# Three scan inputs of batch 1 built in token layout and transposed, pair 9's rows issued ahead of a sum, and two weighted products cut in halves

**Profiler page.** How to read it: one execution, slowest core, us unless ns; L and a number is a source line. 1 busy time by engine, 2 the same in 40 slices (tenths; PEclk the granted TensorE clock), 3 DMA queues, 4 the chain that set the end, 5 groups by cost and what they waited for, 6 DMA issues and landing times. The chain is left out here.

```text
span 199.2 us, 3709 instructions
## 1 busy us (share of the span) xinstructions
PE 178.0 (89%) x1192; PEld 149.1 (75%) x1192; DVE 134.2 (67%) x312; ACT 118.1 (59%) x281; POOL 108.1 (54%) x142
## 2 busy tenths in 40 slices
PE   6898978992994789799989999999989999999992
PEld 4675844741461354499979998999988999999992
DVE  2677999999799979997655627462376664333333
ACT  2619896999435373546767477677455554555530
POOL 4513046789985976797574266444455444444400
PEclk9999999999699589999999999999999999999999
DMA  5960599996760000000000000000000000000000
GB/s 148 330 202 0 126 402 328 330 322 189 195 232 0 0 0 0 0 0 3 2 0 3 2 0 3 0 0 3 0 2 3 0 2 3 26 2 3 0 0 26
DMA packets 7233, 14.38 MB, mean 72 GB/s; under 512 B 512, under 2 KB 3112, under 8 KB 6960
## 3 DMA queue, kind: packets, MB, share of 16 engines
q1 hardware_dynamic: 7216, 14.17, 22.7%
HBM read 13.88 MB, written 0.29 MB: 71 GB/s over the span
## 5 line engine op out<-in xcount | busy, mean ns | idle before, releaser
L964 DVE SCALAR_TENSOR_TENSOR acc<-dbx_ps,comb,acc 128x128 f32<-128x128 f32 x96 | 29.0, 344 | 30.9 <-PE dbx_ps L1252 30.5
L352 POOL TENSOR_TENSOR hc<-hs,cb 128x1024 f32<-128x1024 f32 x15 | 35.3, 2357 | 15.8 <-DVE hs L808 9.8
L1224 PE MATMUL bc_ps<-x_hi,w_hi 128*128 128x256 f32 x128 | 41.6, 325 | 0.8 <-DVE dbx_ps L798 0.8
L648 ACT ACTIVATE hid<-bc_ps,par 128x256 f32<-128x256 f32 x64 | 26.8, 471 | 22.0 <-PE bc_ps L1226 21.9
L370 POOL TENSOR_TENSOR w_lo<-w1b,w_hi 128x256 fp32r<-128x256 f32 x32 | 23.5, 736 | 27.3 <-ACT w_hi L640 27.1
L808 DVE TENSOR_TENSOR_SCAN hs<-da,dbx_ps 128x1024 f32<-128x1024 f32 x16 | 36.4, 2277 | 0.2
L1226 PE MATMUL bc_ps<-x_hi,w_lo 128*128 128x256 f32 x128 | 36.0, 282 | 0.0
L1225 PE MATMUL bc_ps<-x_lo,w_hi 128*128 128x256 f32 x128 | 35.8, 280 | 0.0
L1252 PE MATMUL dbx_ps<-w2b,hid 128*128 128x128 f32 (+1 forms) x256 | 33.9, 276 | 0.8 <-DVE acc L964 0.8
L1252 PE MATMUL dbx_ps<-w2a,hid 128*128 128x128 f32 x256 | 34.1, 276 | 0.4 <-ACT hid L648 0.2
L651 ACT ACTIVATE hid<-bc_ps 128x512 f32<-128x512 f32 x32 | 19.1, 597 | 24.0 <-PE bc_ps L1226 23.8
(11 more groups left out here) (183 smaller groups left out, 224.8 us busy)
## 6 DMA issues: line engine op xcount, KB each, us to landing
w1a<-w_in SPq DMA_DIRECT2D x2, 1024.0 KB, 9.3
cb<-c_rows SPq DMA_DIRECT2D x2, 1024.0 KB, 6.3
w1b<-w_in SPq DMA_DIRECT2D x2, 1024.0 KB, 13.9
cb<-c_rows SPq DMA_DIRECT2D x2, 768.0 KB, 5.5
cb<-taps_in SPq DMA_DIRECT2D x1, 512.0 KB, 5.4
cb<-c_rows SPq DMA_DIRECT2D x2, 256.0 KB, 4.0
par<-packed_in SPq DMA_DIRECT2D x1, 473.0 KB, 3.7
x_cm<-x_in SPq DMA_DIRECT2D x2, 128.0 KB, 2.3
```

Of the source, the lines that this page charges most:

```text
L352: nc.gpsimd.tensor_tensor(hc[p][:], hs[p][:], cb[:, k].rearrange("p i (o t) -> p i o t", o=1).to_broadcast([128, PAIR, DC, T]), ALU.mult). ...
L648: ins = nc.scalar.activation(hid[p][:, c, :], h_ps[p][:, T * c:T * (c + 1)], ACT.Gelu, bias=par[:, bass.ds(u * UC + at, 1)])
L964: nc.vector.scalar_tensor_tensor(acc[k][:, t, :], o_ps[:, w // span % RING, 128 * t:128 * (t + 1)], comb[layer][b][:, t, bass.ds(u, 1)], a ...
L1224: nc.tensor.matmul(h_ps[p][:, T * c:T * (c + 1)], w1_hi[w][:, at], x_hi[b][:], start=True, stop=False)
```

**Timings so far.**

| | before |
|---|---|
| median of 3 runs | 201.72 us (201.49 to 202.03) |
| the profiled execution | 200.95 us, its span 199.2 us |
| PE busy | 178.0 us (89%) |
| DVE busy | 134.2 us (67%) |
| ACT busy | 118.1 us (59%) |
| POOL busy | 108.1 us (54%) |
| 16 scans (DVE, line 808) | 36.4 us, 2277 ns each |
| 15 products dt\*x\*B (DVE, line 798) | 18.4 us, 1224 ns each |
| 15 weighted products (POOL, line 352) | 35.3 us, 2357 ns each |
| 64 decays (ACT, line 571) | 26.4 us, 494 ns each |
| TensorE's granted clock, whole span | 0.974 of full speed |

**Task.**

```python
dt = jax.nn.softplus(dt @ dt_proj_w.T + dt_proj_b)
A = -jnp.exp(A_log)
def step(h, inp):
    dt_t, B_t, C_t, x_t = inp
    dA = jnp.exp(dt_t[..., None] * A)
    h = dA * h + (dt_t * x_t)[..., None] * B_t[:, None, :]
    y = jnp.einsum('bdn,bn->bd', h, C_t)
    return (h, y)
...
y = ys.transpose(1, 0, 2) + xc * D
y = y * jax.nn.silu(z)
out = y @ out_proj_w.T
```

**Patch.** Pairs 11, 13 and 15 (`TURNED`) no longer use spread rows and VectorE. TensorE transposes batch 1's `dtx` to token layout once (`turn`), ScalarE copies it to SBUF and makes the products there with B as its per-partition scale (`token_products`), and TensorE transposes each back into the scan's input bank (`turned_product`). `made(m)` counts the pairs before m that VectorE still makes. Pair 9's rows come ahead of the sum of pair 5, and GpSimd's weighted products of pairs 9 and 10 are cut in two with a reciprocal root between the halves. The last decays, `logit_max` and `softmax_e` change places in the plan, and four scratch tiles of the two batches become shared.

```diff
@@ -64,6 +64,7 @@
 ACC = TT * UNITS
 SPAN = (UNITS // EXPERTS[0], UNITS // EXPERTS[1])
 C_PARTS = ((0, 1), (1, 4), (4, NP))
+TURNED = (NP + 3, NP + 5, NP + 7)
 
 
 COLS = {}
...
@@ -131,15 +132,17 @@
         sz = sb("sz", [128, DC, NB, T])
         b_tok = sb("b_tok", [128, NB, TT, NS])
         c_row = sb("c_row", [NS, NB, T])
-        dt_a = per_batch("dt_a", [128, DC, T])
-        dt_e = per_batch("dt_e", [128, DC, T])
-        dt_l = per_batch("dt_l", [128, DC, T])
-        dt_q = per_batch("dt_q", [128, DC, T])
+        dt_a = [sb("dt_a", [128, DC, T])] * NB
+        dt_e = [sb("dt_e", [128, DC, T])] * NB
+        dt_l = [sb("dt_l", [128, DC, T])] * NB
+        dt_q = [sb("dt_q", [128, DC, T])] * NB
         dt = sb("dt", [128, DC, NB, T])
         dtx = per_batch("dtx", [128, DC, T])
         da = [sb(f"da_{p}", [128, PAIR, DC, T]) for p in range(AHEAD)]
         hs = [sb(f"hs_{p}", [128, PAIR, DC, T]) for p in range(RING)]
         cb = sb("cb", [128, NP, PAIR, T])
+        dtx_tok = xs_b[:].rearrange("p (t c) d -> p t (c d)", t=TT)
+        dbx_tok = [sb(f"dbx_tok_{p}", [128, PAIR, TT, DI]) for p in range(RING)]
         taps_sb = cb[:, NP - DC:NP].rearrange("p c i t -> p c (i t)")
         hc = [sb(f"hc_{p}", [128, PAIR, DC, T]) for p in range(RING)]
         yz = dtx
@@ -214,10 +217,10 @@
 
 
 
-        before_states = {1: ["gate_out", "out_proj"], 2: ["skip_scale"], 3: ["inner_norm", "root_5"], 4: ["logits"], 5: ["softmax_e"],
+        before_states = {1: ["gate_out", "out_proj"], 2: ["skip_scale"], 3: ["inner_norm", "root_5"], 4: ["logits"], 5: ["logit_max"],
                          6: ["lead", "gates_t", "lead_1"]}
         after_states = {1: ["out_norm", "root_3"], 2: ["skip_norm", "skip_stats", "root_4"], 3: ["inner_scale", "to_channel"],
-                        4: ["expert_in", "logit_max"], 5: ["exp_logits", "gates"], 6: ["gates_tc"], 7: ["start_sum", "own_part"]}
+                        4: ["expert_in"], 5: ["exp_logits", "last_tokens", "softmax_e", "gates"], 6: ["gates_tc"], 7: ["start_sum", "own_part"]}
         routed = [["to_channel"], ["expert_in"], ["logits", "logit_max"], ["softmax"], ["gates"]]
         in_experts = [[], [], [], ["gate_out"], ["out_proj", "out_norm"], ["root_3", "skip_norm", "skip_stats"],
                       ["root_4", "inner_norm"], ["root_5"], ["inner_scale"]] + routed + [["gates_t", "gates_tc"],
@@ -233,6 +236,10 @@
                 plan += [(name, layer, b) for name in (groups[k] if k < len(groups) else [])]
             return plan + ([(*work, singles, end)] if singles < end else [])
 
+
+        def made(m):
+
+            return m - sum(p < m for p in TURNED)
 
         plan = [("constants",), ("x_stats", 0), ("x_stats", 1), ("x_norm", 0), ("rows_out",),
                 ("inner_x", 0), ("taps", 0, 0), ("in_proj", 0), ("taps", 0, 1), ("taps", 1), ("x_norm", 1), ("conv", 0), ("conv", 1), ("v", 0),
@@ -251,6 +258,8 @@
                 plan += [("stage_lo", 1), ("stage_lo", 2)]
             if k == 1:
                 plan += [("stage_lo", 3)]
+            if k in (0, 1):
+                plan += [("tokens", TURNED[k])]
             if k == NP - 1:
                 plan += [("experts", 0, 0, 0, 1), ("bias2", 0, 0), ("experts", 0, 0, 1, 2)]
             plan += [("pair_out", 1, k)] + [(name, 0, 0) for name in after_states.get(k, [])]
@@ -357,6 +366,17 @@
                     pool.wait_ge(s["hc_done"], m + (1 + RING))
                     nc.gpsimd.tensor_tensor(hc[p][:, 0], hc[p][:, 0], hc[p][:, 1], ALU.add).then_inc(s["part_6"], 1)
 
+            def weigh_half(k, i):
+                m, p = k + NP, k % RING
+                if i == 0:
+                    pool.wait_ge(s["h_done"], m + (1 + RING))
+                    pool.wait_ge(s["c1_loaded"], 16 * NB)
+                    pool.wait_ge(s["y_done"], m + 1)
+                half = nc.gpsimd.tensor_tensor(hc[p][:, i], hs[p][:, i],
+                                               cb[:, k, i].rearrange("p (o t) -> p o t", o=1).to_broadcast([128, DC, T]), ALU.mult)
+                if i:
+                    half.then_inc(s["hc_done"], 1)
+
             def expert_in(layer, b):
                 if (layer, b) == (0, 0):
                     pool.wait_ge(s["x_hi_ready"], 1)
@@ -419,8 +439,11 @@
                      "root_6": ("6", 1e-6), "root_7": ("7", 1e-5)}
             def in_time(work):
 
-                at, root = work.index(("pair_out", 1, 1)), work.index(("root_3", 0, 0))
-                return work[:at] + [work[root]] + work[at:root] + work[root + 1:]
+                for k, root in ((1, ("root_3", 0, 0)), (2, ("root_4", 0, 0))):
+                    at = work.index(("pair_out", 1, k))
+                    rest = [step for step in work[at + 1:] if step != root]
+                    work = work[:at] + [("weigh_half", k, 0), root, ("weigh_half", k, 1)] + rest
+                return work
 
             for step, *arg in in_time(plan):
...
@@ -572,11 +597,27 @@
                                                    scale=a_neg[:, c * NS + k * PAIR + i:c * NS + k * PAIR + i + 1])
                 ins.then_inc(s["da_done"], 1)
 
+            def token_products(m):
+
+                j = TURNED.index(m)
+                if j >= RING:
+                    act.wait_ge(s["dbx_pe"], j - RING + 1)
+                for i in range(PAIR):
+                    for t in range(TT):
+                        n = PAIR * (m % NP) + i
+                        ins = nc.scalar.activation(dbx_tok[j % RING][:, i, t, :], dtx_tok[:, t, :], ACT.Identity,
+                                                   scale=b_tok[:, m // NP, t, n:n + 1])
+                ins.then_inc(s["dbx_tok_ready"], 1)
+
             def pair_in(b, k):
 
                 for j in (range(AHEAD) if b and k == 0 else (k + AHEAD - 1,) if b else (k,)):
-                    if j < NP:
+                    if j < NP - b:
                         decays(b, j, (j + NP * b) % AHEAD)
+                if (b, k) == (1, 0):
+                    act.wait_ge(s["turn_ps"], 1)
+                    nc.scalar.activation(dtx_tok, f_ps.rearrange("p (t d) -> p t d", t=TT), ACT.Copy).then_inc(s["turned"], 1)
+                    act.wait_ge(s["turned"], 1)
 
             def stage(u):
                 high_part(0, u, u)
@@ -627,6 +668,11 @@
                 ins.then_inc(s["x_full"], 1)
                 act.wait_ge(s["x_full"], k + 1)
                 nc.scalar.activation(x_hi[b][:], x_full[b][:], ACT.Copy).then_inc(s["x_hi_ready"], 1)
+                if k == 0:
+                    decays(1, NP - 1, (2 * NP - 1) % AHEAD)
+
+            def last_tokens(layer, b):
+                token_products(TURNED[-1])
 
             def softmax(layer, b):
 
@@ -793,14 +839,17 @@
                 if b:
                     dve.wait_ge(s["dtx_ready"], 1)
                 dve.wait_ge(s["h_done"], m + 1)
-                dve.wait_ge(s["b_ready"], m + 1)
+                dve.wait_ge(s["b_ready"], made(m) + 1)
                 rows = (y_ps if m == 1 else b_ps).rearrange("p (i o t) -> p i o t", i=PAIR, o=1)
                 nc.vector.tensor_tensor(dbx[p], dtx[b][:].rearrange("p (o c) t -> p o c t", o=1).to_broadcast([128, PAIR, DC, T]),
                                         rows.to_broadcast([128, PAIR, DC, T]), ALU.mult).then_inc(s["dbx_done"], 1)
 
             def states(b, k, p):
                 m = k + NP * b
-                dve.wait_ge(s["dbx_done"], m + (1 + RING))
+                if m in TURNED:
+                    dve.wait_ge(s["dbx_pe"], TURNED.index(m) + 1)
+                else:
+                    dve.wait_ge(s["dbx_done"], made(m) + (1 + RING))
                 dve.wait_ge(s["da_done"], m + 1)
                 dve.wait_ge(s["hc_done"], m + 1)
                 flat = (hs[p][:].rearrange("p i c t -> p (i c t)"), da[m % AHEAD][:].rearrange("p i c t -> p (i c t)"),
@@ -809,7 +858,7 @@
 
             def pair_in(b, k):
                 m = k + NP * b + 1
-                if 1 < m < NB * NP:
+                if 1 < m < NB * NP and m not in TURNED:
                     inputs(m // NP, m % NP, m % RING)
 
             def pair_out(b, k):
@@ -1132,7 +1181,7 @@
             def spread_b(b, k):
 
                 m = k + NP * b
-                pe.wait_ge(s["dbx_done"], {0: 0, 1: 0, 2: 1}.get(m, m) + RING)
+                pe.wait_ge(s["dbx_done"], {0: 0, 1: 0, 2: 1}.get(m, made(m)) + RING)
                 for i in range(PAIR):
                     n = k * PAIR + i
                     for t in range(TT):
@@ -1140,6 +1189,25 @@
                                                   b_tok[:, b, t, n:n + 1].to_broadcast([128, 128]), ident[:])
                 ins.then_inc(s["b_ready"], 1)
 
+            def turn():
+
+                pe.wait_ge(s["dtx_ready"], 1)
+                for t in range(TT):
+                    for c in range(DC):
+                        ins = nc.tensor.transpose(f_ps[:, 128 * (DC * t + c):128 * (DC * t + c + 1)], dtx[1][:, c, 128 * t:128 * (t + 1)], ident[:])
```

(32 more changed lines are left out.)

**Outcome.** The edit saved 0.63% of the run time.

The changed kernel took 200.12 us (median of 4 runs, 199.97 to 200.45) against 201.86 us before (4 runs, 201.49 to 202.03): a ratio of 0.9937 with a 95% interval of 0.9908 to 0.9966. By that ratio it is faster by 0.6%, less than half of the 1.3% (2.7 us) that was forecast. The medians of this round lie 1.74 us apart, but against the medians of the kernel before in the later rounds, 201.44 to 201.49 us, the gain is 1.3 to 1.4 us.

The account below looks back on a forecast made before the run. VectorE was taken to set the pace from 53 us through the last scan, then TensorE from 83.86 us. Scans about 3.4 us earlier, of which TensorE's queue passes 2.7 us: 201.7 - 2.7 = 199.0 us, range 197.0 to 201.2.

Parts of the forecast that it names:

- three products, 3.4 us off VectorE, of which 2.7 us reach TensorE's first expert output: Batch 1's scans: three products leave VectorE, scans end about 3.4 us earlier, TensorE's output of 83.86 us only some 2.7 us.
- new waits on the scaled skip and on the logits: On the scaled skip and on the logits: new short waits were expected to cost some 0.5 us each.
- the 0.74 us wait: Ahead of VectorE's add into t_tok: this wait should shrink, since GpSimd takes the root between two halves of a weighted product.
- the moved rows bring nothing to the gate: Batch 0's gate: rows ahead of a sum remove the product's 1.41 us wait, yet gate_out still comes near 57.8 us.
- The way to the other side: TensorE's queue: transposes waiting for ScalarE hold later work by 1.5 us per pair, giving about 202.8 us; slower 0.10.
- ScalarE's products fit into its idle time: On ScalarE: its twelve small products were expected to fit into idle time.

**Why the prediction was wrong in size.**

**The main cause.** In the timed runs the kernel became faster because small work was reordered; what the three products added there cannot be told from nothing. With all products put back on VectorE the kernel took 200.38 us, with them on ScalarE 200.12 us, before the change 201.5 to 201.9 us. With TensorE's first idle time filled so that the clock stayed up there, the kernel before took 199.91 us, the one with only the moved work (rows, halves, decays, logits and softmax, and the shared scratch tiles) 198.94 us, and the whole change 198.81 us: 0.97 us of the 1.10 us belong to the moves, and 0.13 us to the products, where the intervals of the two ratios overlap (0.9827 to 0.9888 and 0.9859 to 0.9922). In the profiles the moves removed VectorE's waits of 0.73 us for ScalarE's norm and 0.26 us for the logits, and the time fell by the same amount.

**What failed: the term "three products, 3.4 us off VectorE, of which 2.7 us reach TensorE's first expert output".** The prediction put the whole gain, 201.7 - 2.7 = 199.0 us, on this term. The 3.4 us did leave, but in the timed runs the end moved by 0.13 us (filled) and 0.26 us (not filled). In the two filled kernels, which start the scan of pair 9 together at 57.3 us, it can be followed:

| point | products on VectorE | on ScalarE | gain so far |
|---|---|---|---|
| scan of pair 10 starts | 61.73 | 60.61 | 1.12 |
| clamp of the scaled skip starts | 63.92 | 63.48 | 0.44 |
| scan of pair 12 starts | 70.25 | 68.71 | 1.54 |
| scan of pair 13 starts | 74.07 | 74.04 | 0.03 |
| scan of pair 14 starts | 79.10 | 77.94 | 1.16 |
| first expert output on TensorE | 81.77 | 81.30 | 0.47 |
| batch 1's gate on VectorE | 88.62 | 88.62 | 0.00 |
| batch 1's output projection | 89.87 | 89.78 | 0.09 |

The first product's time went into a 0.62 us wait for the norm that ScalarE makes from GpSimd's root: neither got shorter. The second's went into waits of 1.14 and 0.37 us for pair 14's rows and the logits, which stand in TensorE's queue behind a sum and the turn to channels; in that profile TensorE was at 0.50 of its clock there, and most of this loss is that low clock (below). The third's went partly into TensorE, where two sums and the last turned product follow each other without a gap, and the rest at the handover from the scans to the gate. The prediction allowed 0.5 us each for new waits on the scaled skip and on the logits, and these measured 0.62 and 0.37 us. It put at nothing the wait for pair 14's rows (1.14 us) and the one for TensorE's bias sum ahead of the handover (0.64 us). Its own terms, 3.4 and 0.74 us off and two waits of 0.5 us on, also add up to 3.1 us for the scans and not to the 3.4 us that it stated; the last two scans came 2.42 us earlier in the changed kernel, and 1.16 us between the two filled kernels.

**How much of the loss is the clock.** The timed difference of 0.13 us is not the price of the queues alone. Busy time and granted clock of TensorE from 70 to 72 us, in the filled changed kernel, in the changed kernel and in the filled kernel with its products on VectorE:

```profile
70.00:72.00 2.00, 2.00 (x9) 0.50 0.00 0
70.00:72.00 2.00, 1.78 (x4) 1.00 0.00 0
70.00:72.00 2.00, 1.58 (x10) 1.00 0.00 0
```

From batch 0's gate to the scan of pair 12 the two profiles of the whole change run alike (12.02 us filled, 12.03 us not filled); to the scan of pair 13 they take 17.35 and 16.12 us, against 17.38 us in the filled kernel with its products on VectorE. So at full clock the products gained 1.26 us up to that scan, and the low clock took 1.23 us of it. The same count, from each profile's own first gate on, leaves the first low stretch out:

| profile | clock near 70 us | gate to first expert output | gate to batch 1's gate |
|---|---|---|---|
| before, filled | 0.50, 65.7 to 69.1 | 26.11 | 32.96 |
| before | 0.50, 64.0 to 70.9 | 26.11 | 32.96 |
| moves, products on VectorE, filled | full | 25.08 | 31.93 |
| moves, products on VectorE | 0.50, 70.4 to 73.8 | 25.49 | 32.35 |
| whole change, filled | 0.50, 69.4 to 72.8 | 24.61 | 31.93 |
| whole change | full | 23.69 | 31.01 |

At full clock the moves are worth 1.03 us at both points, and the products 1.39 us at the first expert output and 0.92 us at batch 1's gate; where the clock fell near 70 us in the filled changed kernel, 0.92 us of that were gone. So with a clock that stays up the output came 2.42 us earlier after the gate, not far from the 2.7 us that the prediction named, but 1.03 us of it came from the moves, of which it had named only the 0.74 us wait, and the gain at the first expert output is not the gain of the kernel, since the handover takes 0.47 us of it. These are single profiles. One of the four timed runs of the filled changed kernel took 198.00 us, 0.94 us under the 198.94 us with the products on VectorE, which would fit a run without that low stretch; it has no profile. That the products bring the low stretch on is not shown: TensorE sat idle for 2.1 to 2.2 and then 2.4 us ahead of it in both profiles of the whole change, and the clock fell in one and not in the other.

**The handover.** VectorE's product of the last states (two inputs in SBUF) and GpSimd's sum of two halves start almost together, and which comes first decides. VectorE, then GpSimd, in the filled kernel with its products on VectorE:

```profile
83.83 1.22 DVE L870 TENSOR_TENSOR hc<-hs,cb 128x1024 f32<-128x1024 f32 x1
...
83.89 2.31 POOL L365 TENSOR_TENSOR hc<-hc 128x512 f32<-128x512 f32 x1
```

And in the filled changed kernel:

```profile
83.37 2.23 DVE L876 TENSOR_TENSOR hc<-hs,cb 128x1024 f32<-128x1024 f32 x1
...
83.25 1.27 POOL L367 TENSOR_TENSOR hc<-hc 128x512 f32<-128x512 f32 x1
```

Whichever starts 0.06 to 0.12 us later takes 1.0 us longer, and in the changed kernel that is VectorE, which is on the path to the gate. It regains some of it in its own sum behind the product (1.10 us, where it took 1.66 us), so the handover costs 0.47 us: the first expert output gained 0.47 us and batch 1's gate 0.00 us. The same 2.23 to 2.25 us stand in all five profiles with the products on ScalarE, and 1.22 us in all six with them on VectorE. The Trainium skill, page "SBUF — State Buffer", section "SBUF: two separate sides", says that a VectorE operation with two SBUF inputs and a GpSimd operation that reads SBUF share one port pair as an exclusive lock, that the first to start holds it for its whole instruction and that the other blocks fully. The durations here agree with that: 1.22 becomes 2.23 us, and 1.27 becomes 2.31 us.

**What held: the moved rows bring nothing to the gate.** The prediction said that VectorE's product of pair 9 would lose its 1.41 us wait and that the gate of batch 0 would stay near 57.8 us, since TensorE has the same sums to do. The product did come 1.33 us earlier, and undoing the move alone gave 200.43 us against 200.12 us. Filled, the gate starts at 56.7 us with and without the moved rows.

**What was missed there: the clock.** This is the second step that failed: the gate came at 58.74 us, 0.9 us late, since TensorE ran at 0.50 of its clock for longer in this execution (48.0 to 54.8 us against 50.4 to 53.8 us), so that two sums and their rows took 6.63 us instead of 5.66 us. Both kernels pay for it in their timed runs: six filling matmuls in the idle 2.8 us gave the changed kernel 1.3 us (200.12 to 198.81) and the kernel before 1.6 us (201.49 to 199.91) by the medians. The Trainium skill, page "TensorE: Matmul & The Clock Gate", section "What's actually happening", says that the throttled state is the default and that activity releases it. The rows agree: full speed stayed through the stretch only where the idle time was filled, or by chance in the profile of the kernel with the late turn.

**The way to the other side.** The prediction feared that turned products would hold up TensorE's queue, to 202.8 us. With TensorE's transposes of `dtx` moved behind the third sum the kernel took 202.86 us, slower than before, but that the two numbers agree is luck, since it came about through ScalarE: its copy, eight token products and eight decays are 7.0 us in one queue ahead of the skip's norm, which made VectorE wait 3.09 us; behind that wait TensorE idled for 3.68 us and then, at the 0.50 clock that it had had since 64.5 us, delayed pair 14's rows by another 1.6 us against the changed kernel. "ScalarE's products fit into its idle time" held where the transposes stood, but with only 0.45 us left ahead of the norm.

**What stays open.** The halves do nothing by themselves (201.28 us against 201.49; filled, 199.99 against 199.91), and taking them out of the full change costs nothing either (200.12 us). So the 0.97 us need the moved decays and logits, with or without the halves; these were not run alone, so their shares are not known. Nor is it known why the clock falls near 70 us in some executions and not in others, and what filling TensorE's idle time there as well would give.

**What to carry to other kernels.**

Busy time taken off the engine that sets the pace is worth only what remains after the next waits: before moving an operation, list for each interval which other queue could end it and how much later that queue is. Here the operation saved 3.4 us and met 2.8 us of such waits within 26 us, while moving a few short instructions past long ones gave 1.0 us. Compare TensorE's granted clock in both profiles, too, before a wait is put down to a queue: about 0.9 us of the products' gain was lost in a stretch at half clock. Look also at what the moved work stands in front of on the engine that takes it: four transposes issued behind one sum, and not ahead of it, made the kernel 2.7 us slower, since a norm stood behind ScalarE's block.

**What the runs showed of the hardware.**

Fillers that compute nothing paid for themselves: 2.8 us of matmuls in an idle gap of TensorE lowered the time by 1.3 to 1.6 us in two kernels, because the two sums behind the gap then took 3.66 instead of 5.72 us. The time of two of the filled kernels hardly varied: the one with products on VectorE ran four times within 0.04 us, where its unfilled form ranged over 1.75 us, and the filled kernel before within 0.28 us, against 2.1 us unfilled; the filled changed kernel still ranged over 0.93 us. How long the clock stayed at 0.50 differed between profiles with the same 2.80 us of idle time ahead: from 3.4 us (before) to 6.8 us (changed), and not at all in one. A 0.1 us shift in which of VectorE and GpSimd starts first swapped which of them lost 1.0 us.
